# First stage of a ViT tower: ones on another engine, gates mixed in groups, filler products, another image order

## What was changed

The three memsets of ones leave GpSimd and become three ScalarE activations behind the copy of the weights' high half. GpSimd's subtraction for the weights' low half waits for the third expanded gate matrix. VectorE waits, level by level, for the constants that it reads. The gates are mixed for images 0 to 3, then two images are expanded, then images 4 to 15 are mixed. TensorE runs products of a constant with itself, whose results nothing reads: four ahead of the spreading, fourteen behind the gates' last product. `SYNTH` becomes 2, 3, 3, 3, 3, 2.

```diff
-SYNTH = (2, 2, 2, 3, 3, 4)
+SYNTH = (2, 3, 3, 3, 3, 2)
@@ GpSimd
-            pool.wait_ge(s_cst, CONSTANTS)
-            pool.memset(KP[KQ:P, 0:2, :, :], 1.0).then_inc(s_ones, 1)
-            pool.wait_ge(s_ones, 1)
-            pool.memset(KP[KQ:P, 2:RING, :, :], 1.0).then_inc(s_ones, 1)
-            pool.wait_ge(s_ones, 2)
-            pool.memset(Va[:, :, :, :, :, 1], 1.0).then_inc(s_ones, 1)
...
             pool.wait_ge(s_w1, 1)
+            pool.wait_ge(s_gx, 3)
             pool.tensor_tensor(w1L[:, :, :, :], w1_sb, w1H[:, :, :, :], ALU.subtract).then_inc(s_w1, 1)
@@ ScalarE
             nc.scalar.copy(w1H[:, :, :, :], w1_sb).then_inc(s_w1, 1)
+            act.wait_ge(s_cst, 4)
+            one = half[:, 0:1].rearrange("p (a b c) -> p a b c", a=1, b=1)
+            for r in range(0, RING, 2):
+                nc.scalar.activation(KP[KQ:P, r:r + 2, :, :], one[KQ:P].to_broadcast([P - KQ, 2, HU, S]), ACT.Identity,
+                                     bias=1.0, scale=0.0).then_inc(s_ones, 1)
+            nc.scalar.activation(Va[:, :, :, :, :, 1].rearrange("p b t h d -> p (b t h) d"),
+                                 half[:, 0:1].rearrange("p (a b) -> p a b", a=1).to_broadcast([P, 2 * TT * H, D]),
+                                 ACT.Identity, bias=1.0, scale=0.0).then_inc(s_ones, 1)
@@ VectorE
-                if l == 2:
-                    dve.wait_ge(s_cst, CONSTANTS)
+                dve.wait_ge(s_cst, (18, 10, 6)[l])
...
+            dve.wait_ge(s_cst, CONSTANTS)
             dve.tensor_reduce(MJ, ident[:, :].rearrange("p (i b) -> p i b", b=8), AX, ALU.add)
...
-            for m in range(4):
-                tt_(PROD[:, :, m, :, :], CF[:, :, m:m + 1, :].to_broadcast([P, B, 8, 3]),
-                    DK[:, m:m + 1, :, :].to_broadcast([P, B, 8, 3]), ALU.mult)
-            dve.drain()
-            dve.tensor_reduce(G8, PROD, AX, ALU.add)
-            dve.drain()
+            def mixing(n0, n1):
+
+                for m in range(4):
+                    tt_(PROD[:, n0:n1, m, :, :], CF[:, n0:n1, m:m + 1, :].to_broadcast([P, n1 - n0, 8, 3]),
+                        DK[:, m:m + 1, :, :].to_broadcast([P, n1 - n0, 8, 3]), ALU.mult)
+                dve.drain()
+                dve.tensor_reduce(G8[:, n0:n1], PROD[:, n0:n1], AX, ALU.add)
+                dve.drain()
...
-                if n + 1 < B:
+                if 0 < n < B - 1:
                     expand(n + 1)
...
+            mixing(0, 4)
             expand(0)
+            expand(1)
+            mixing(4, B)
             prologue(dve, synth, slot)
@@ TensorE
-            pe.wait_ge(s_cst, CONSTANTS)
+            def keep_busy(count, dst):
+
+                for _ in range(count):
+                    mm(dst, half[:, 0:1].to_broadcast([P, P]), half[:, 0:1].to_broadcast([P, S]), start=True, stop=True)
+
+            pe.wait_ge(s_cst, 4)
+            keep_busy(4, PM[:, 0:S])
...
             mm(PM[:, 0:B * NJ], ONES[0:nk, :], QS[0:nk, :], start=True, stop=True).then_inc(s_zps, 1)
+            keep_busy(14, S1[:, 1024:1024 + S])
+            pe.wait_ge(s_cst, CONSTANTS)
```

## The computation

```python
for _ in range(3):
    cur, h, v, d = _dwt2(cur); details.append((h, v, d))
aw = sigmoid(cur.reshape(B, -1) @ Wa + ba)
rec = cur * aw[:, :, None]
for (h, v, d), (Wd, bd) in zip(reversed(details), det_params):
    w = softmax(stack([h, v, d], axis=1).reshape(B, -1) @ Wd + bd)
    rec = _idwt2(rec, h * w[:, 0], v * w[:, 1], d * w[:, 2])      # "synthesis"
h = rec
h = h + attention(layernorm(h))        # 16 heads, causal softmax, float32
h = h + experts(layernorm(h))          # argmax picks one of 8 per image
```

## Where the time went without the edit

| what | value |
|---|---|
| median of three runs (lowest to highest) | 552.38 us (548.4 to 553.56) |
| profiled execution, its span | 550.26 us, 548.5 us |
| busy: TensorE, VectorE, GpSimd, ScalarE | 91%, 72%, 60%, 59% |
| 128 gate products on the chain | 27.67 to 41.66 us |
| first product of the first synthesis | 52.33 us |
| four products of L1356: at 52.33 us, at 67.85 us | 2.05 us, 0.86 us |
| granted TensorE clock, 45 to 55 us | 0.50 |
| weights' low half on GpSimd (L503), from 28.35 us | 4.42 us |
| last synthesis product (on the chain) | 110.39 us |

### One profiled run, no edit

How to read it: one execution, slowest core, us unless ns; L and a number is a source line. 1 busy time by engine, 2 the same in 40 slices (tenths; PEclk the granted TensorE clock), 3 DMA queues, 4 the chain that set the end, 5 groups by cost and what they waited for, 6 DMA issues and landing times.

```text
span 548.5 us, 13246 instructions
## 1 busy us (share of the span) xinstructions
PE 496.5 (91%) x4494; PEld 415.7 (76%) x4494; DVE 392.4 (72%) x700; ACT 325.5 (59%) x516; POOL 331.6 (60%) x462
## 2 busy tenths in 40 slices
PE   1992888999999999999999998998888999999996
PEld 1691666877787778777877776786567989999996
DVE  6596445675887688768877785786669777777765
ACT  1200223267776677677766777676577676787771
POOL 8130223257877686778777766865366675766761
PEclk9996889999999999999999999999789999999999
DMA  8600015348666857685767876667123444454421
GB/s 245 204 2 0 1 29 88 59 69 131 115 119 106 136 104 120 103 133 105 125 106 143 130 125 100 115 106 203 63 79 135 156 154 144 152 179 168 154 88 39
DMA packets 75375, 62.17 MB, mean 113 GB/s; under 512 B 7312, under 2 KB 70848, under 8 KB 75328
## 3 DMA queue, kind: packets, MB, share of 16 engines
q1 hardware_dynamic: 74480, 61.37, 51.8%
q10 hardware_dynamic: 848, 0.19, 0.2%
HBM read 23.52 MB, written 4.19 MB: 51 GB/s over the span
## 4 chain that ended last, share of the span: by engine, by line
PE 76%; DVE 7%; ACT 5%; issue 5%; DVEq 2%; POOL 2%; SPq 1%; DMA 0%; POOLq 0%; ACTq 0%
PE PO L1425 8%; PE PM L1506 5%; PE PM L1310 4%; PE S L1402 4%; PE S L1375 4%; PE S L1310 4%; PE S L1311 4%; PE S L1312 4%; PE PM L1312 4%; PE PM L1311 4%; PE S L1356 3%; PE PO L1310 3%; PE PO L1311 3%; PE PO L1312 3%; PE S L1371 3%
## 5 line engine op out<-in xcount | busy, mean ns | idle before, releaser
L499 POOL TENSOR_SCALAR_AFFINE_SELECT PT<-PT 128x512 f32<-128x512 f32 x128 | 78.4, 636 | 64.1 <-ACT PT L803 64.1
L803 ACT ACTIVATE PT<-S 128x1536 f32<-128x1536 f32 x64 | 92.7, 1448 | 8.7 <-PE S L1406 7.9
L1122 DVE TENSOR_REDUCE mx<-S 128x4 f32<-128x1024 f32 x64 | 76.7, 1199 | 27.8 <-PE S L1375 27.8
L1425 PE MATMUL PO<-PT,Va 128*32 128x256 f32 (+1 forms) x1024 | 56.2, 338 | 5.3 <-POOL PT L499 5.3
L457 POOL TENSOR_TENSOR QR<-QF,QB 128x512 f32<-128x512 f32 x32 | 37.0, 1157 | 37.7 <-ACT QB L760 37.3
L1098 DVE RECIPROCAL SC<-SC 128x256 f32<-128x256 f32 x32 | 55.6, 1737 | 0.2
L1425 PEld LDWEIGHTS PO<-PT,Va 128*32 128x32 f32 x1024 | 27.4, 110 | 27.7 <-issue 8.5
L1125 DVE TENSOR_REDUCE mx<-S 128x4 f32<-128x512 f32 x64 | 43.4, 679 | 5.7 <-PE S L1391 5.7
L781 ACT COPY OS<-PO 128x512 f32<-128x512 f32 x32 | 18.7, 586 | 40.6 <-PE PO L1425 40.6
L1402 PE MATMUL S<-QK 98*128 98x256 bf16 x256 | 39.6, 278 | 3.5 <-DMA QK<-mB 2.5
L1310 PE MATMUL PM<-xTH,w1H 128*128 128x256 f32 x128 | 38.9, 304 | 3.9 <-DVE xTL L1106 3.6
(11 more groups left out here) (204 smaller groups left out, 1517.3 us busy)
## 6 DMA issues: line engine op xcount, KB each, us to landing
QK<-QB SPq DMA_DIRECT2D x192, 128.0 KB, 3.9
farena<-in_wx SPq DMA_DIRECT2D x16, 515.0 KB, 3.9
farena<-in_wx SPq DMA_DIRECT2D x16, 512.0 KB, 3.7
hN<-in_x SPq DMA_DIRECT2D x8, 512.0 KB, 9.2
AU<-OS SPq DMA_DIRECT2D x32, 128.0 KB, 3.9
SC<-OS SPq DMA_DIRECT2D x32, 128.0 KB, 3.6
out_h<-fin SPq DMA_DIRECT2D x15, 256.0 KB, 2.1
QK<-mB SPq DMA_DIRECT2D x64, 4.0 KB
```

What stands on the lines that cost most here:

```text
L499: pool.affine_select(out=v, in_=v, compare_op=ALU.is_ge, fill=0.0, base=0, pattern=[[0, GH], [1, P]], channel_multiplier=-1).then_inc(s_se ...
L803: nc.scalar.activation(PT[:, g, :], S2[:, :], ACT.Exp, scale=float(D) ** -0.5).then_inc(s_exp, 1)
L1122: dve.tensor_reduce(m[:, 1, :], S1[:, 0:1024].rearrange("p (h q) -> p h q", h=GH), AX, ALU.max).then_inc(s_mx, 1)
L1425: ins = mm(dst, vb[:, kt, h, :, :].rearrange("p d c -> p (d c)"), pr, start=(kt == 0), stop=(kt == 1), skip_group_check=True)
```

## A guess before measuring

A chain of constants, spreading, gate products, short gate operations and synthesis bounds the start; TensorE is nine tenths busy afterwards. Savings 8 + 2 + 3 - 3 + 1 make 11 us, giving 541 us, range 536 to 547.

## On the chip

Change in run time: -1.5%.

The kernel takes 542.77 us after the change (median of four runs, 541.53 to 544.31) against 550.69 us before: ratio 0.9852, 95% interval 0.981 to 0.9894. The profiled execution has a span of 540.0 us against 548.5.

What follows compares the result with a forecast made beforehand.

Steps and rivals of the forecast that it cites:

- Spreading, 8 us forecast: First stage: signed rows near 10 us, fast 384-column pairs, spreading done near 19 us; gate products end near 33.5, not 41.7.
- Image sums follow the gate products: VectorE's image sums, ending with the gate products, move earlier too, as the 3.85 us sum loses GpSimd's subtraction beside it.
- Mixing four images first, 2 us: Before the first synthesis: mixing four images first cuts the 1.75 us reduction and four products, saving 2 us.
- Clock behind the gates, 3 us: First two syntheses: filler products keep the clock up, four-product groups take 0.86 instead of 2.05 us, saving 3 us.
- Given back, 3 us: Among first syntheses: twelve images' mixing and GpSimd's 4.4 us subtraction beside joins and statistics cost a charged 3 us.
- Image order, 1 us: Before the first scores: the new image order fills some waits, counted as 1 us.
- The way to a slower end: ScalarE's ones delay the gates' exponential, subtraction stretches VectorE, TensorE's clock falls: about 556 us; slower given 0.03.

## Looking back

### Why the prediction came true, and where a step of it failed

Forecast were 541 us and a range of 536 to 547; measured were 542.77 us. The main cause is that the rows for the spreading stand earlier, because the memsets of ones leave GpSimd and VectorE waits level by level for its constants. Before, VectorE's first copy began only behind all constants and then lasted 3.62 us, until the GpSimd memset beside it (3.51 us) ended. With these two edits alone in the old kernel the gate products start at 22.02 us instead of 27.67 and the time is 543.83 us beside 551.21, ratio 0.9868 (0.9796 to 0.9939); the whole change has 0.9852 (0.981 to 0.9894).

The last level's signed rows came at 10.74 us instead of 16.41. With the memsets put back on GpSimd, and all else as after the change, two later copies take 3.07 and 1.81 us instead of 0.23 and these rows come at 14.52 us, so 3.8 of the 5.7 us are due to the memsets and 1.9 to the waits. What the memsets are worth in the whole time is not shown: that kernel took 545.11 us, ratio 0.9891 (0.9849 to 0.9933), and its gate products started at 24.78 us, only 0.9 us later than after the change.

The Trainium skill bears on this: SBUF — State Buffer, "Who interferes with whom", says that VectorE and GpSimd share a port pair as an exclusive lock, that copies in a two-port mode contend for it, and that a VectorE operation with two SBUF inputs contends with GpSimd instructions that read SBUF, not with those that only write. The traces agree as far as they go: copies last until a memset ends (3.62 us beside 3.51), a sum of two tensors passes under a memset in its usual 0.56 us, and an expansion with two SBUF inputs waits (2.09 us instead of 0.69) for GpSimd's subtraction, which reads. No run here shows in which mode the copies ran.

Point by point:

- **Spreading, 8 us forecast.** This is the step that failed. The rows came 5.7 us earlier, nearly as forecast, but the forecast also had the fillers (products whose results nothing reads, run to keep TensorE busy) make most of the wide 384-column products fast, and they did not: the granted clock was 0.52 from 9 to 16 us and 0.53 from 19.4 to 23, pairs took 1.28 us instead of 0.65 in both halves of the spreading, and the profiled gain was 3.8 us. With four more fillers in TensorE's pause from 7.1 to 8.8 us no pair was slow in the profiled execution and the gate products started at 19.23 us. The four fillers at the very start alone bought nothing measurable: with the ones and the waits but no filler the products started at 22.02 us, with the change at 23.89.
- **Image sums follow the gate products.** True: they ended at 34.5 us, ahead of the products' end at 37.9. They had ended 0.2 us ahead of it before the change too, and with the subtraction early again 0.3 us, so its move was not needed for that.
- **Mixing four images first, 2 us.** It was 2.40 us, from 10.67 to 8.27 between gate products and synthesis.
- **Clock behind the gates, 3 us.** Between the two profiles the first two syntheses gained 3.04 us. With the fourteen fillers left out they lost 2.24 us of it and the first group of four products took 2.05 us; but 0.6 us came back, as the fourth image's expansion waits for GpSimd either way. Net worth: 1.6 us. The 3.04 us are not all the fillers': without any, the same stretch took 8.30 us before the change, 6.80 with the ones and the waits alone and 7.50 with only the fourteen left out.
- **Given back, 3 us**, for the mixing of twelve images and GpSimd's subtraction among the first syntheses. It was only 1.4 us, all from the subtraction holding VectorE's expansion for the fourth image (with the subtraction early the delay was gone). The mixing of the other twelve images cost nothing visible: the third synthesis followed right on the product before it.
- **Image order, 1 us.** With the old order put back the way from the gate products to the first product with softmax weights was 0.7 us longer, but one group of four products in it took 1.91 us instead of 1.03 at a lower clock; the worth is not shown.
- **The way to a slower end**, ScalarE's ones delaying the gates' exponential, did not occur: the ones took 8.3 us and were done at 34.1 us, the exponential came at 40.85.

The forecast fall was 11 us; the two profiles differ by 8.5 us and the medians by 7.9. That the time still came out near the forecast is in part luck. A gain sized too high (8 for 3.8) met a loss sized too high (3 for 1.4) and a somewhat larger saving in the mixing, and the median before, with a fourth run, is 550.69 us and not the 552.38 from which the 11 us were taken.

Open is how much the parts beside the ones and the waits add in whole times: 0.9852 against 0.9868 is inside both intervals, though the stretch behind the gate products is 4.9 us shorter in the trace (with the ones and the waits alone it is 2.0 us shorter). The fillers, the mixing in groups and the image order without the ones and the waits were not run.

### What to carry to other kernels

A short VectorE copy that lasts until a GpSimd instruction beside it ends was, in this kernel, waiting for that instruction: look for such pairs, and move the GpSimd work to ScalarE or to a time when VectorE has nothing to do that meets it. Wait for the constants that are read, not for all. Filler products paid here where they closed a pause just ahead of wide products, and four at the very start alone showed no gain; look at the duration of a known product afterwards, not at the busy share.

### What the runs showed that was not expected

- TensorE at 100% busy for 7 us (9 to 16 us after the change) stayed at a granted clock of 0.52, its lower level of 1.2 GHz; it rose to 0.98 while it ran small products with 32 and 64 rows, and fell again with the wide ones. With the pause before them (7.1 to 8.8 us) closed by fillers the same products ran at full speed throughout: a pair took 0.65 us.
- Four programs that are the same up to the gate products (the change, and it without the later fillers, with the subtraction early, and with the old image order) started them at 23.89, 21.22, 21.91 and 23.50 us. In the first and last the wide products of the second half were slow again, in the other two they were not. So one profile of this stage is good to some 2.7 us; what decides the second fall is not settled.
- The granted clock can read 1.00 where products run at half rate: from 14.4 to 21 us before the change it reads 1.00, and a 384-column pair in it (at 18.96 us) took 1.28 us, as pairs do after the change where it reads 0.52.
